# Four-layer graph attention: fewer filler products, masks in two steps, layer 3's ELU with its negative part on ScalarE and GpSimd

## The edit

- The filler products become ten instead of fourteen (one is left in the second half of the program), and the warm-up has six products instead of seven.
- For all eight graphs of layer 3 (stage D) ScalarE computes relu(-o) and then exp of its negative in place of the single exp(o); this equals min(exp(o), 1). VectorE's `positive` waits for the first of the two, and the addition of the second moves from VectorE (`negative`) to GpSimd (`add_below`). Layer 4 (E) keeps the former way.
- `make_masks` becomes two steps, `edge_mask` (for stages 0 and B) and `all_mask` (for C, D and E), with a semaphore each and placed at different points.
- The order of calls on all four compute engines and the assignment of PSUM banks are new, and with them what each TensorE step waits for.

```diff
@@ -29,7 +29,7 @@
 TOPK_ROUNDS = 2
 BANKS, BANK_WORDS = 8, 512
 
-WARM_UP = 7
+WARM_UP = 6
 
 SRC2, DST2, SRC3, DST3, SRC4, DST4, B2, BL = range(8)
 ROWS = 8
...
@@ -43,25 +43,24 @@
 
 
 BANK = {
-    "warm": (0,), "fill": (0, 1, 1, 1, 1, 1, 1, 0, 3, 2, 4, 2, 3, 0), "w1T1": (0,), "cf1": (0,),
-    "tr0": (1, 2, 0, 4, 6, 7, 4, 1), "bb1": (3,), "w1T0": (4,), "xr": (0, 2, 5, 6, 7, 6, 5, 3), "cf0": (4,),
-    "t1": (1,), "xl": (3, 5, 7, 1, 3, 6, 6, 1), "m": (0,), "z": (3, 1, 5, 2, 2, 5, 5, 3),
-    "pt": (3, 4, 2, 6, 5, 3, 7, 3), "c": (7,), "ot": (3, 4, 6, 5, 6, 5, 7, 2), "w2s": (3,),
-    "xm": (1, 6, 2, 6, 5, 4, 6, 4), "zB": (1, 7, 1, 4, 4, 0, 6, 3), "ptB": (7, 2, 2, 3, 3, 4, 6, 3),
-    "oB": (7, 1, 6, 3, 2, 4, 2, 3), "tr1": (7, 6, 2, 6), "v": (2, 7, 4, 0, 4, 6, 1, 5), "gt": (5, 6, 7, 0),
-    "sC": (5, 0, 2, 5, 2, 7, 4, 5), "ptC": (4, 3, 6, 3, 7, 3, 7, 7), "oC": (3, 3, 6, 3, 0, 7, 1, 2),
...
@@ -231,6 +230,7 @@
 
         ROW = {"B": DIM + 1, "D": DIM, "E": DIM}
         COL = {"B": DIM, "D": DIM + 1, "E": DIM + 1}
+        BELOW = {"D": 8}
         LAYER = {"C": 1, "D": 2, "E": 3}
 
         def scores1(half):
...
@@ -352,31 +352,38 @@
                 nc.gpsimd.tensor_tensor(res[k + 1][:, p, g, :], res[k][:, p, g, :], above(p, g), ALU.add)\
                     .then_inc(sem(f"t{X}"), 1)
 
+            def add_below(X, u):
+                p, g = where(u)
+                new = res[LAYER[X] + 1][:, p, g, :]
+                pool.wait_ge(*done(f"m{X}", u))
+                pool.wait_ge(*done(f"e{X}", u))
+                nc.gpsimd.tensor_tensor(new, new, elu(p, g), ALU.add).then_inc(sem(f"t{X}"), 1)
+
+            make_ident()
+            make_masking()
...
             scale_exps("C", 5)
             scale_exps("C", 6)
+            add_below("D", 0)
+            reciprocal_std(2, 3)
...
             scale_exps("D", 2)
             scale_exps("D", 3)
-            reciprocal_std(2, 5)
+            add_below("D", 1)
             reciprocal_std(2, 6)
             reciprocal_std(2, 7)
             scale_exps("D", 4)
             scale_exps("D", 5)
+            add_below("D", 2)
+            add_below("D", 3)
+            reciprocal_std(3, 1)
+            reciprocal_std(3, 2)
+            reciprocal_std(3, 3)
             scale_exps("E", 0)
             scale_exps("D", 6)
             scale_exps("D", 7)
...
@@ -568,7 +583,7 @@
             def scores0(u, after=None):
                 p, g = where(u)
                 bank_free(after)
-                pe.wait_ge(*done("mk", p))
+                pe.wait_ge(*done("mka", p))
                 pe.wait_ge(*done("xbl", u))
                 pe.wait_ge(*done("xbr", u))
                 z = bank("z", u)
...
@@ -619,7 +634,7 @@
             def scores(X, u, after=None):
                 p, g = where(u)
                 bank_free(after)
-                pe.wait_ge(*done("mk", p))
+                pe.wait_ge(*done("mka" if X == "B" else "mkb", p))
                 pe.wait_ge(*done({"B": "xn", "D": "wcD", "E": "wcE"}[X], u))
                 dst = bank(f"z{X}", u)[:, 0:NODES]
                 nc.tensor.matmul(dst, val[:, p, g, COL[X]:COL[X] + 1].to_broadcast([P, P]), ident[:, :], start=True,
...
@@ -672,8 +687,8 @@
                     ins = mm(dst, qT(p, c)[:, g, :], cols(hT1[:, p, c, :], g), False, c == KC - 1)
                 ins.then_inc(sem("sC"), 1)
 
+            fill(0)
             warm_up()
-            fill(0)
             turn_w1(1)
             fill(1)
             fill(2)
@@ -681,220 +696,216 @@
             fill(4)
             fill(5)
             fill(6)
-            fill(7, after=("w1tc1", 0))
             score_columns(1)
-            turn_norm(0, 0)
+            turn_norm(0, 0, after=("w1tc1", 0))
             turn_norm(0, 1)
+            fill(7)
             fill(8)
             spread_b1()
-            turn_w1(0)
-            values0(1, 0, after=("coefl1", 0))
-            values0(1, 1, after=("lo0", 1))
+            turn_w1(0, after=("lo0", 0))
+            values0(1, 0, after=("lo0", 1))
+            values0(1, 1, after=("coefl1", 0))
             score_columns(0, after=("w1tc0", 0))
-            bilinear_right(after=("lo0", 0))
-            values0(0, 0, after=("b1p", 0))
-            turn_norm(0, 2, after=("xbr", 0))
-            turn_norm(0, 3, after=("coefl0", 0))
-            values0(0, 1)
-            turn_norm(0, 4)
+            bilinear_right(after=("xbr", 0))
+            values0(0, 0, after=("coefl0", 0))
+            values0(0, 1, after=("xbr", 1))
+            turn_norm(0, 2, after=("b1p", 0))
+            turn_norm(0, 3)
+            scores0(0, after=("xbl", 0))
+            turn_norm(0, 4, after=("xbl", 1))
             turn_norm(0, 5)
-            bilinear_whole(after=("lo0", 2))
-            scores0(0, after=("xbl", 0))
-            fill(9, after=("xbr", 1))
-            scores0(1, after=("t1c", 0))
-            values0(1, 2, after=("xbl", 1))
-            values0(1, 3, after=("lo0", 4))
-            values0(0, 2, after=("lo0", 5))
-            values0(0, 3, after=("az", 1))
...
-            scores0(6, after=("az", 5))
-            scores0(7, after=("xbr", 7))
-            fill(10, after=("eu", 1))
-            attend0(2, after=("pc", 3))
-            attend0(3, after=("az", 6))
-            fill(11, after=("pc", 2))
-            sum_w2(after=("az", 7))
-            values_b(0, after=("xbl", 7))
-            values_b(1, after=("eu", 2))
-            fill(12, after=("b2s", 0))
-            turn_weights0(4, after=("eu", 3))
...
+            attend("D", 2, after=("vb", 4))
             attend("D", 3, after=("pcD", 3))
-            turn_norm(2, 6, after=("mxD", 4))
-            turn_norm(2, 7, after=("pcD", 2))
-            values("D", 6, after=("mxE", 0))
-            values("D", 7, after=("mD", 3))
-            fill(13, after=("rl2", 7))
-            turn_norm(3, 1, after=("wcD", 6))
-            scores("D", 6, after=("mD", 2))
-            scores("D", 7, after=("rl2", 6))
+            turn_norm(2, 7, after=("rl2", 6))
+            values("D", 6, after=("pcD", 2))
+            values("D", 7, after=("mxE", 0))
+            turn_norm(3, 1, after=("mD", 3))
+            scores("D", 6, after=("rl2", 7))
+            scores("D", 7, after=("wcD", 6))
             turn_weights("D", 4, after=("wcD", 7))
-            turn_weights("D", 5, after=("mxD", 5))
-            values("E", 1, after=("wcD", 5))
-            attend("D", 4, after=("pcD", 4))
-            turn_norm(3, 2, after=("mxD", 7))
-            turn_norm(3, 3, after=("mxD", 6))
-            attend("D", 5, after=("pcD", 5))
...
@@ -1029,198 +1040,216 @@
                 nc.scalar.activation(elu(p, g), bank(f"o{X}", u)[:, 0:DIM], ACT.Exp, bias=-1.0 if X == "C" else 0.0)\
                     .then_inc(sem(f"e{X}"), 1)
 
+            def below_zero(X, u):
+                p, g = where(u)
+                act.wait_ge(*done(f"o{X}", u))
+                nc.scalar.activation(elu(p, g), bank(f"o{X}", u)[:, 0:DIM], ACT.Relu, scale=-1.0).then_inc(sem(f"r{X}"), 1)
+
+            def below_exp(X, u):
+                p, g = where(u)
+                act.wait_ge(*done(f"r{X}", u))
+                nc.scalar.activation(elu(p, g), elu(p, g), ACT.Exp, scale=-1.0).then_inc(sem(f"e{X}"), 1)
+
             w1_high(1)
+            coef_high(1)
...
+            copy_turned(2, 6)
+            scaled("D", 4)
             scaled("D", 5)
             scaled("E", 0)
+            below_zero("D", 2)
+            below_zero("D", 3)
+            copy_turned(2, 7)
             exponentials("D", 4)
-            elu_exp("D", 2)
-            elu_exp("D", 3)
-            copy_turned(2, 6)
-            copy_turned(2, 7)
             exponentials("D", 5)
-            exponentials("E", 0)
+            below_exp("D", 2)
             copy_values("D", 6)
             copy_values("D", 7)
+            copy_turned(3, 1)
+            below_exp("D", 3)
             scaled("D", 6)
-            copy_turned(3, 1)
             scaled("D", 7)
             copy_weights("D", 4)
+            exponentials("E", 0)
             exponentials("D", 6)
             exponentials("D", 7)
             copy_weights("D", 5)
...
@@ -1330,14 +1359,17 @@
                 nc.vector.tensor_scalar(norm[:, p, g, :], res[k][:, p, g, :], mv[:, p, g, 0:1], 0.0,
                                         ALU.subtract, ALU.max).then_inc(sem(f"norm{k}"), 1)
 
-            def make_masks(p):
+            def edge_mask(p):
                 once(dve, p, "masking")
                 dve.wait_ge(sem(f"adj_in{p // G}"), 16)
                 nc.vector.scalar_tensor_tensor(out=mask0[:, p, :, :], in0=adj_s[:, p, :, :], scalar=0.0,
                                                in1=offdiag[:, :].unsqueeze(1).to_broadcast([P, G, P]),
-                                               op0=ALU.is_le, op1=ALU.mult)
+                                               op0=ALU.is_le, op1=ALU.mult).then_inc(sem("mka"), 1)
+
+            def all_mask(p):
+                dve.wait_ge(sem(f"adj_in{p // G}"), 16)
```

(262 more changed lines are left out.)

568 lines of the change are left out of this document (237 added, 331 removed), and 18 rows, old and new, of tables (BANK, GROUPS).

## What the kernel has to compute

```python
def _L2_gnn_ref(h, adj, W, a):                       # "layer 3", prefix D in the kernel
    Wh = jnp.einsum('bnf,fo->bno', h, W)
    a1, a2 = (a[:F_out, 0], a[F_out:, 0])
    e = (Wh @ a1)[:, :, None] + (Wh @ a2)[:, None, :]
    e = jnp.where(e > 0, e, ALPHA * e)
    e = jnp.where(adj > 0, e, NEG_INF)
    attention = jax.nn.softmax(e, axis=2)
    topk_vals = jax.lax.top_k(attention, K_NUM)[0]
    attention = jnp.where(attention < topk_vals[:, :, -1:], 0.0, attention)
    return jax.nn.elu(jnp.einsum('bij,bjo->bio', attention, Wh))
...
h = jnp.maximum(_layernorm(x, axis=-1), 0.0)
x = x + _L0_gnn_ref(adj, h, ...)     # two stages: 4 heads (names ending in 0), then one head (B)
h = jnp.maximum(_layernorm(x, axis=-1), 0.0)
x = x + _L1_gnn_ref(h, adj, ...)     # bilinear scores (C)
h = jnp.maximum(_layernorm(x, axis=-1), 0.0)
x = x + _L2_gnn_ref(h, adj, ...)     # additive scores, top 16 (D)
h = jnp.maximum(_layernorm(x, axis=-1), 0.0)
x = x + _L3_gnn_ref(h, adj, ...)     # additive scores (E)
```

## The kernel as it stood

| what | us |
|---|---|
| median of 2 runs (lowest, highest) | 126.19 (126.07, 126.32) |
| the profiled execution's own time | 125.91 |
| its span on the slowest core | 124.2 |
| busy: PE, DVE, ACT, POOL | 118.2, 103.2, 87.8, 62.4 |

### Its profile

One profiled execution on the slowest core, in us unless ns is written; L12 is line 12 of the kernel. 1 busy time (PEld: TensorE's weight loads), 2 busy tenths in 40 slices (PEclk: granted clock), 3 DMA queues, 4 the chain that ended last, 5 costly groups with the idle time before them and its releaser, 6 DMA issues.

```text
span 124.2 us, 2791 instructions; the slowest of 8 cores (123.1 to 124.2 us)
## 1 busy us (share of the span) xinstructions
PE 118.2 (95%) x815; PEld 104.7 (84%) x815; DVE 103.2 (83%) x405; ACT 87.8 (71%) x319; POOL 62.4 (50%) x95
## 2 busy tenths in 40 slices
PE   6999999999999999999999999999999989999960
PEld 4886998999999999999999999899888677877620
DVE  1248689999996984999997988299999999998792
ACT  2305257999999999863188166768679977899970
POOL 2130420292486867577474677549595512755220
PEclk9999999999999999999999999999999999999998
DMA  3999992000000000000000000000000000000224
GB/s 59 245 249 311 279 364 108 3 0 0 5 0 0 0 0 5 0 0 3 5 3 0 3 0 5 0 0 0 3 0 5 0 0 0 0 5 5 84 82 172
DMA packets 4257, 6.22 MB, mean 50 GB/s; under 512 B 657, under 2 KB 2705, under 8 KB 4114
## 3 DMA queue, kind: packets, MB, share of 16 engines
q1 hardware_dynamic: 3952, 6.03, 16.0%
q10 hardware_dynamic: 290, 0.01, 0.1%
HBM read 4.99 MB, written 1.05 MB: 49 GB/s over the span
## 4 chain that ended last, share of the span: by engine, by line
PE 83%; ACT 9%; DVE 4%; POOL 1%; issue 1%; DVEq 0%; ACTq 0%
PE ps L448 68%; PE ps L553 3%; PE ps L586 3%; PE ps L577 3%; PE ps L637 2%; ACT val L1013 2%; ACT work L1000 2%; ACT work L993 2%; ACT work L1029 2%; PE ps L625 2%; DVE res L1462 1%; PE ps L542 1%; ACT hTf L962 1%; PE ps L486 1%; DVE res L1469 1%; ACT work L1007 1%
## 5 line engine op out<-in xcount | busy, mean ns | idle before, releaser
L448 PE MATMUL ps<-w_s,split 128*128 128x260 f32 (+1 forms) x192 | 26.7, 290 | 0.0
L321 POOL TENSOR_TENSOR rstd<-mv,minus_half 128x1 f32<-128x1 f32 x32 | 18.0, 578 | 13.9 <-DVE mv L1318 13.8
L448 PEld LDWEIGHTS ps<-w_s,split 128*128 128x128 f32 x192 | 24.2, 189 | 0.1
L448 PE MATMUL ps<-val,work 128*128 128x256 f32 x64 | 18.2, 387 | 0.0
L1311 DVE BATCH_NORM_STATS2 stats<-res 128x6 f32<-128x256 f32 x32 | 13.1, 414 | 5.0 <-DMA res<-in_x 3.3
L448 PE MATMUL ps<-w_in,hTf 128*128 128x258 f32 x64 | 16.3, 385 | 0.5 <-ACT hTf L962 0.5
L345 POOL TENSOR_SCALAR work<-work,rden 128x128 f32<-128x128 f32 x24 | 9.7, 406 | 13.8 <-DVE rden L1414 13.7
L327 POOL TENSOR_TENSOR work<-work,rden 128x512 f32<-128x512 f32 x8 | 8.8, 1106 | 13.3 <-DVE rden L1360 13.3
L448 PEld LDWEIGHTS ps<-w_in,hTf 128*128 128x128 f32 x64 | 11.2, 190 | 2.6 <-issue 1.1
L339 POOL TENSOR_TENSOR split<-work,split 128x512 fp32r<-128x512 f32 x8 | 10.6, 1329 | 5.3 <-DVE split L1385 5.3
L976 ACT ACTIVATE work<-work,nmax 128x128 f32<-128x128 f32 x32 | 12.4, 405 | 0.0
(11 more groups left out here) (113 smaller groups left out, 302.4 us busy)
## 6 DMA issues: line engine op xcount, KB each, us to landing
w_in<-in_w SPq DMA_DIRECT2D x4, 256.0 KB, 8.8
res<-in_x SPq DMA_DIRECT2D x4, 256.0 KB, 7.3
rows_s<-in_rows SPq DMA_DIRECT2D x1, 1024.0 KB, 12.1
out<-res SPq DMA_DIRECT2D x8, 128.0 KB, 1.7
adj_s<-in_adj SPq DMA_DIRECT2D x2, 256.0 KB, 8.4
w_in<-in_w SPq DMA_DIRECT2D x1, 512.0 KB, 10.3
wl_in<-in_wl SPq DMA_DIRECT2D x1, 256.0 KB, 5.2
alt_in<-in_alt SPq DMA_DIRECT2D x1, 256.0 KB, 6.6
```

What stands on the lines that cost most here:

```text
L321: nc.gpsimd.tensor_tensor(rstd[:, p, g:g + 1], mv[:, p, g, 1:2], minus_half[:, :], ALU.pow)\
L448: return nc.tensor.matmul(out_, lhsT, rhs, start=start, stop=stop)
```

## Forecast, written ahead of the run

TensorE and VectorE were taken to bound the kernel together, with VectorE full in the last third. 126.2 us less 0.6 (layer 3's additions) and 0.7 (fillers) gave 124.9 us, range 123.0 to 126.8.

## On the chip

The edit hardly moved the run time (-0.39%).

| what | before | changed |
|---|---|---|
| median, us (runs) | 126.17 (37) | 125.60 (38) |
| ratio of the changed kernel to the one before, 95% interval | | 0.9961 (0.9950 to 0.9973) |
| the profiled execution's own time, us | 125.91 | 125.36 |
| its span on the slowest core, us | 124.2 | 123.6 |
| busy PE, DVE, ACT, POOL, us | 118.2, 103.2, 87.8, 62.4 | 116.6, 103.0, 89.7, 66.9 |

The kernel became 0.4 per cent faster, about 0.5 us, where 1.3 us were forecast. 125.6 us lies in the stated range, but most of the forecast gain is missing.

What follows compares the result with a forecast made beforehand.

Steps and rivals of the forecast that it cites:

- The split masks, new orders and new banks add no work: Whole kernel: split masks, new orders and banks add no work, can remove or make small waits; credited with nothing.
- Fillers, 0.7 us credited: TensorE: four fewer filler products in the body, at most 1.7 us; some only fill remaining waits, so 0.7 us credited.
- The one that was measured for the forecast, 0.42 us: TensorE: the filler product at 101.31 us held the queue until 101.73 us, 0.42 us; four are at most 1.7 us.
- Moving layer 3's addition to GpSimd, 0.6 us credited: Layer 3: eight VectorE additions go, 3.3 us; 2.9 us started between 84 and 110 us; 0.6 us credited.
- Mostly swapped for a full ScalarE.: Last third: VectorE's 2.9 us mostly exchanged for ScalarE at 19.7 of 20 us, so only 0.6 us credited.
- The final ten microseconds pass to ScalarE, at 9.28.: Kernel's end, before the change: the last ten microseconds are bound by ScalarE, busy for 9.28 us.
- The way to a slower end: Layer 3's negative part, over 0.7 us longer per graph, delays layer 4's statistics; tail grows about 1.5 us, to 127.7 us.
- The warm-up product, worth nothing: Warm-up: the one filler product fewer stands where the loads are awaited, so it is worth nothing.

## Review

### Why the prediction was wrong

The main cause of the measured outcome: taking four filler products out gives 0.44 us by itself in the kernel before (ratio 0.9965, where the whole change has 0.9961), and putting four back into the changed kernel takes it away again (from 125.60 to 126.16 us). Everything else in the change sums to nothing, within about 0.2 us. It shortens the tail (from layer 2's last residual at 94 us to layer 4's last addition) by about 0.55 us and lengthens the middle (from stage 0's last ELU at 58 us to that residual) by about 0.8 us, and 0.6 us of that loss is one meeting of a VectorE and a GpSimd instruction: with GpSimd made to wait until VectorE's normalisation had ended, the changed kernel took 125.13 us, 1.1 us below the kernel before, where 1.3 us were forecast.

- **"The split masks, new orders and new banks add no work", credited with nothing.** This is the step that failed. It allowed that the orders might make small waits, and priced them at nothing; one meeting that they made was worth 0.6 us. The list of work is the same, but its duration is not. VectorE lost 3.3 us of additions and its busy time fell by 0.2 us. About 2 us of the 3.1 us between are casts and normalisations from SBUF to SBUF: placed anew, some of them overlap an instruction of GpSimd and last until about 0.15 us after its end. The eighth normalisation of layer 2 took 1.44 us for a usual 0.4, on the chain of waits, and TensorE stood for 0.64 us behind it. The profile of before has the sign of it already: the same normalisation ranges from 370 to 930 ns.

  The Trainium skill, SBUF — State Buffer, section "Who interferes with whom", says that a VectorE `cast` or `tensor_scalar` in its two-port form and a GpSimd instruction exclude each other for the whole length of the one that issued first. By that rule, the traces agree: masks of 0.28 us, moved into idle time of VectorE, ended 0.14 to 0.16 us after the GpSimd instructions that had started before them, one of them 1.14 us after its own start. Of the normalisation they show only that it ended 0.15 us after GpSimd's instruction; the two starts are 0.01 us apart, too close to say which was first.

- **Fillers, 0.7 us credited.** The mechanism was right, the term too large. Four in the middle gave 0.44 us in the old order and 0.53 us in the new one. Their places in TensorE's queue were worth 1.19 us (0.32, 0.32, 0.32 and 0.23 us), so a little over a third came back. The one that was measured for the forecast, 0.42 us, was the longest of them and stood elsewhere.

- **Moving layer 3's addition to GpSimd, 0.6 us credited.** Not settled as a single price. The tail did become 0.55 us shorter, but this holds the new orders too, and that it is the size of the credit is luck, as the reason given for the credit was wrong (next point). Move and orders are bound together: undone in the new order the kernel takes 1.8 us more, and made alone in the old one it takes 3.7 us more, as VectorE then waits 4.0 us for GpSimd's additions.

- **"Mostly swapped for a full ScalarE."** The reason given for so small a credit was wrong. ScalarE did fill, 10.00 of 10 us between 100 and 110 us. But with its eight extra passes left out (exp(o) alone, without the clipping at one, ScalarE at 9.11 us) the time was 126.07 us, no shorter. The chain of waits then runs over VectorE up to 102.6 us, at 9.78 and 9.61 of 10 us, and over TensorE behind it. A chain that names ScalarE for a stretch did not mean that less work for ScalarE would shorten it.

- **"The final ten microseconds pass to ScalarE, at 9.28."** Misread: between 110 and 120 us of the kernel before TensorE was busy for 9.74 us, more than ScalarE. The chain of waits does run over ScalarE from 112.1 to 118.4 us. No term of the sum hung on it.

- **The way to a slower end** (the longer path per graph, 0.69 us by its rows and not over 0.7, delays layer 4's statistics) is real, and it is what happens when the orders do not answer to it: 129.83 us. In the changed kernel other steps stand between an addition and the statistics that need it, and the wait is 0.6 us in all.

- **The warm-up product, worth nothing.** Nothing contradicts it: the changed kernel and the kernel before without its four fillers, which keeps seven, have the same ratio. It was not tried alone.

The granted clock of TensorE is 0.992 to 0.998 over the cores of the changed kernel and 0.988 to 1.000 before, at the 2.4 GHz level practically throughout, so the fillers that went had not been paying for themselves by it.

### What to carry to other kernels

When an order changes, the list of work with its median durations does not give the sum: look at the longest of each VectorE kind that goes from SBUF to SBUF (here `cast`, `tensor_scalar` and a product of two SBUF operands, but not the statistics) and at what GpSimd ran meanwhile, and where such a meeting lies on the chain, try holding GpSimd back. Idle time of VectorE under a long GpSimd instruction was no slot for such a step here, while an addition with an operand in PSUM kept its 0.41 us there. Take fillers out where the clock does not need them, but do not credit all of the time that they hold (here a little over a third came back), and move an addition to a slower engine only together with work that fills its consumer's wait.

### What the runs showed that was not expected

- A wait that was added made the kernel faster by 0.6 us (125.60 to 125.13 us, ratio to before 0.9961 and 0.9910), as it only changed which of two instructions went first: 0.41 and then 1.28 us, in the place of 1.28 and 1.44 us side by side.
- Time lost or won in the middle is carried to the end almost whole: with the five VectorE steps moved, 1.4 us at 58 us became 1.35 us at 120 us; with the added wait, 0.9 us ahead at 94 us (0.25 us of it already there at 58 us, ahead of the edit) became 0.95 us.
- Three masks of 0.28 us, moved without any change of their own, came to 1.14 us for one and 1.84 us for two.
